# Maxima that run 14 fills ahead in place of 12, with the shifts transposed one group earlier

### What does this kernel compute?

```python
qkv = x @ W_attn.T + b_attn                 # q, k, v by heads; q and k times a position factor
att = einsum('bhqd,bhkd->bhqk', q, k) / sqrt(8)
att = softmax(where(causal, att, lowest))
y   = einsum('bhqk,bhkd->bhqd', att, v) @ W_proj.T + b_proj
x   = layernorm(x + y)
x   = layernorm(x + moe(x))                 # top 2 of 8 experts, 128 -> 512 -> 128, relu
```

### What does the change do?

AHEAD goes from 12 to 14, so the last two maxima fills of the next unit stand beside fills 24 and 25 (of 40) of this one and not beside 26 and 27; group 7 is fills 24 to 27. The job `mt+` moves from behind group 8 to behind group 7, and `otr0` (transposed outputs), or `k1+` in the second quarter, takes the place behind group 8. The split on GpSimd keeps its place at group 7.

```diff
-AHEAD = 12
+AHEAD = 14
@@ SIDE
-    [(2, "xt0-"), (3, "otr1-"), (4, "ont1-"), (5, "y1-"), (6, "rl0-"), (7, "otr0"), (8, "mt+"), (9, "xt1-"),
+    [(2, "xt0-"), (3, "otr1-"), (4, "ont1-"), (5, "y1-"), (6, "rl0-"), (7, "mt+"), (8, "otr0"), (9, "xt1-"),
      (11, "rk0-")],
-    [(0, "rl1-"), (2, "otr1-"), (4, "q0+"), (5, "k0+"), (6, "q1+"), (7, "k1+"), (8, "mt+"), (9, "otr0"),
+    [(0, "rl1-"), (2, "otr1-"), (4, "q0+"), (5, "k0+"), (6, "q1+"), (7, "mt+"), (8, "k1+"), (9, "otr0"),
      (11, "rk1-")],
-    [(2, "otr1-"), (7, "otr0"), (8, "mt+")],
-    [(2, "otr1-"), (4, "v0+"), (5, "v1+"), (7, "otr0"), (8, "mt+"), (9, "ont0"), (10, "y0")],
+    [(2, "otr1-"), (7, "mt+"), (8, "otr0")],
+    [(2, "otr1-"), (4, "v0+"), (5, "v1+"), (7, "mt+"), (8, "otr0"), (9, "ont0"), (10, "y0")],
```

### What did one profiled run look like?

One profiled execution on the slowest core, in us unless ns is written; L12 is line 12 of the kernel. 1 busy time (PEld: TensorE's weight loads), 2 busy tenths in 40 slices (PEclk: granted clock), 3 DMA queues, 4 the chain that ended last, 5 costly groups with the idle time before them and its releaser, 6 DMA issues. The chain is left out here.

```text
span 819.4 us, 17908 instructions
## 1 busy us (share of the span) xinstructions
PE 692.5 (85%) x5614; PEld 441.3 (54%) x5614; DVE 523.0 (64%) x1310; ACT 449.2 (55%) x942; POOL 301.9 (37%) x395
## 2 busy tenths in 40 slices
PE   3999999999999998999989899999512999999900
PEld 2655455555545564545545554533312999999900
DVE  5887888888988887898867998820440222222246
ACT  3026767666677665567756666766101555555415
POOL 6011242221235542123634221462260355555566
PEclk8559999999999997999979999986655999999965
DMA  3414115213304414021530420010144978777474
GB/s 100 78 30 85 51 32 74 55 28 67 94 4 94 88 31 94 28 66 28 93 77 22 88 67 3 8 32 14 42 140 144 299 232 225 226 228 228 121 183 125
DMA packets 64165, 76.35 MB, mean 93 GB/s; under 512 B 8125, under 2 KB 50879, under 8 KB 64080
## 3 DMA queue, kind: packets, MB, share of 16 engines
q1 hardware_dynamic: 54640, 63.66, 31.8%
q0 software_dynamic: 4544, 8.47, 3.3%
q10 hardware_dynamic: 4896, 3.15, 1.5%
HBM read 43.88 MB, written 14.76 MB: 72 GB/s over the span
## 5 line engine op out<-in xcount | busy, mean ns | idle before, releaser
L674 ACT ACTIVATE pt<-ring_exp 128x512 f32<-128x512 f32 (+2 forms) x640 | 320.3, 557 | 214.3 <-PE ring_exp L1064 210.8
L764 DVE TENSOR_REDUCE neg<-ring_max 128x1 f32<-128x512 f32 (+3 forms) x640 | 368.0, 630 | 60.8 <-PE ring_max L1048 44.0
L1043 PE MATMUL ring_max<-k_st,q_st 62*128 62x512 f32 (+3 forms) x768 | 269.7, 436 | 21.9 <-DVE neg L764 12.6
L1064 PE MATMUL ring_exp<-q_st,k_st 64*128 64x512 f32 (+3 forms) x768 | 248.0, 422 | 8.2 <-DMA q_st<-shift_t 3.3
L1043 PEld LDWEIGHTS ring_max<-k_st,q_st 62*128 62x128 f32 x768 | 135.7, 199 | 107.6 <-DVE neg L764 89.2
L1080 PE MATMUL o_bank<-pt,v_aug 128*32 128x512 f32 (+3 forms) x1536 | 173.6, 526 | 8.8 <-ACT o_t L682 3.9
L1064 PEld LDWEIGHTS ring_exp<-q_st,k_st 64*128 64x128 f32 x768 | 130.1, 194 | 73.0 <-ACT pt L674 45.7
L565 POOL TENSOR_SCALAR_AFFINE_SELECT pt<-pt 128x512 f32<-128x512 f32 x128 | 81.1, 635 | 208.0 <-ACT pt L674 207.5
L1048 PE MATMUL ring_max<-mask_r,mask_l 64*128 64x64 bf16 x1024 | 112.3, 203 | 0.0
L1325 POOL DMA_INDIRECT y_dram<-y_gated,dest_i x78 | 76.7, 983 | 82.5 <-DVE y_gated L1407 70.7
L1402 DVE TENSOR_TENSOR y_sum<-yp,w 128x256 f32<-128x256 f32 x39 | 16.6, 425 | 114.8 <-PE yp L1475 114.8
(11 more groups left out here) (132 smaller groups left out, 445.6 us busy)
## 6 DMA issues: line engine op xcount, KB each, us to landing
w<-in_w_all SPq DMA_DIRECT2D x39, 578.0 KB, 4.2
xin<-rows_dram SPq DMA_DIRECT2D x39, 130.0 KB, 2.8
rows<-x_dram SPq DMA_DIRECT2D x16, 256.0 KB, 3.3
q_st<-high SPq DMA_DIRECT2D x60, 64.0 KB
k_st<-high SPq DMA_DIRECT2D x60, 64.0 KB
q_st<-qk SPq DMA_DIRECT2D x60, 64.0 KB
k_st<-qk SPq DMA_DIRECT2D x60, 64.0 KB
x_res<-in_x SPq DMA_DIRECT2D x4, 512.0 KB, 3.9
```

The source lines that it names most:

```text
L674: act.activation(pt[:, slot, head_slice(heads), 0:w], ring_exp[(FILL0[g] + k) % RING_EXP][:, 0:len(heads) * w] .rearrange("p (h w) -> p h ...
L764: dve.tensor_reduce(neg[:, q % 2, piece, head_slice(heads), i], ring_max[n % RING_MAX][:, 0:len(heads) * w].rearrange("p (h w) -> p h w", ...
L1043: last = pe.matmul(out, q_st[rows, q, h // 2, P * i:P * (i + 1)], k_st[rows, q, h // 2, k0:k0 + w], start=True, stop=not diag)
L1064: last = pe.matmul(ring_exp[s % RING_EXP][:, place * w:(place + 1) * w], k_st[rows, q, h // 2, P * j:P * (j + 1)], q_st[rows, q, h // 2, q ...
```

### How long did it take before?

| | |
|---|---|
| time, median of three runs (lowest to highest) | 814.72 us (812.06 to 823.11) |
| the profiled execution's own time | 821.21 us |
| its span | 819.4 us |
| TensorE matmul busy | 692.5 us (85%) |
| VectorE busy | 523.0 us (64%) |
| ScalarE busy | 449.2 us (55%) |
| GpSimd busy | 301.9 us (37%) |
| mean granted clock of TensorE, share of full | 0.884 |

### Faster or slower?

Slower: a run takes 5.3% more time than it did.

The changed kernel took 859.89 us (857.43 to 872.11), against 817.57 us for the kernel before in the same comparison: 1.0528 times as long, with a 95% interval of 1.0466 to 1.059. That is some 43 us, and lies outside the predicted range.

A forecast was written before the change was run, and what follows sets the result against it. TensorE, working strictly in order, was taken to set the pace in the attention part. 815 us plus 15 of stalls, minus 3 gained, and a little for the clock gave 829 us, range 818 to 841.

The forecast's parts named there:

- the earlier maxima cost nothing: Next unit's maxima end two fills earlier, moving no arithmetic; units with nothing on GpSimd should not wait; no cost counted.
- A little for the clock: Stalls of TensorE risk stretches at a lower clock; a small, unsized addition to the sum.
- the stand in the second quarter: TensorE's transpose of the shifts waits some 3.1 us for GpSimd's split; three such units give 9.3 us.
- the stands behind the scatters: Third quarters and two fourth quarters: the transpose waits 1.2 us because GpSimd scatters before the split; together 6 us.
- the gain at the shift rows: Shift rows have longer to land, so at most TensorE's 3.3 us of waits for them come back.

### Why was the prediction wrong, and where it was right?

**The main cause.** The lead of 14 fills moves the seam between two units' maxima into the middle of group 7. There the last maxima fill of one unit and the first of the next, which share a PSUM buffer (40 fills over 3 buffers), have only two weight fills between them. TensorE stands 0.55 to 1.08 us at 14 seams until VectorE has read the buffer, with the products with the values and a weight fill queued behind, and its clock is low more often. With the lead of 14 alone, the transposition left in its old place, the kernel took 1.0529 times as long as before, the whole change 1.0528 times. With the lead of 14 and only the products with the values of group 7 moved into the seam, it took 1.0006 times as long. The same move on the kernel before changed nothing (0.9978). In the whole change this move gave back 21 of the 43 us (838.41 us), since there the transposition still stood; with GpSimd's third low part moved behind the split of the shifts as well, the kernel took 823.91 us.

**Wrong: that the earlier maxima cost nothing.** The prediction took the lead as a pure gain of slack: units with nothing on GpSimd "should not wait". I asked only who waits for the last maxima, and not what the next maxima wait for. Before, a job of the side bank, such as a transposition of outputs (0.65 us), and a weight fill covered the reduction; the change took the seam away from the group boundary where they stood. In the one unit that had no such job there, TensorE stood 0.56 us already before the change. This is the step that failed, and it made the size of the miss: 14 us were forecast and about 43 us measured, and with the seam mended the whole change took 838.41 us, which lies inside the predicted range of 818 to 841 us.

**Wrong in size: the clock.** "A little for the clock" was about two thirds of the growth in the middle of the kernel: 29.7 of 44.2 us are longer busy time on nearly as many matmuls, with the mean granted clock down from 0.97 to 0.91. With the lead of 14 alone it was 31.7 of 34.6 us. Read microsecond by microsecond there are 11 stretches at a low clock between the second and the last transposition after the change, and 5 before. The Trainium skill, page "TensorE: Matmul & The Clock Gate", section "A second HAM failure mode: psum-queue depth-cycling", tells of a kernel in which short idle spells of TensorE, from cycling PSUM buffers, made the clock swing between its two levels. The 11 low stretches against 5 here agree.

**Right: the stand in the second quarter.** The transposition moved ahead of a split that GpSimd can make only behind ScalarE's high part of group 7. 3.1 us was forecast, and 3.12, 3.03 and 3.03 us were measured. With the one low part that GpSimd makes from it moved behind the split, the kernel took 847.85 us and not 859.89 us, so the stands are worth about 12 us beside the stands at the seam; with the seam mended they were worth 14.5 us (838.41 and 823.91 us). They are the second cause.

**Half right: the stands behind the scatters.** 1.2 us in each of five units was forecast. In the changed kernel four of the five do not show: TensorE was already held at the seam and came to the transposition late. With the seam alone mended all five appear. With the low part moved as well they are 0.86 to 2.0 us, 6.1 us together, and the kernel is 1.1% slower than before.

**Wrong: the gain at the shift rows.** The 3.3 us of waits for the DMA of the shift rows were to come back. They were 4.1 us after. In the kernels with parts of the change or mends they ran from 0.8 us (the third low part moved) to 8.4 us (the lead of 14 alone, with the seam mended), in no order that follows the lead or the place of the transposition. The traces show where TensorE waits for these rows, but not which queued work delays them; that was not tried.

**What stays open.** The two mends do not act apart: the lead alone loses as much as the whole change, though mending the second-quarter stands in the whole change saves 12 us. The intervals, some 0.6 to 0.9% each way, leave room for a small part of that. Which stand sets off which fall of the clock was not isolated either: of the 11 low stretches two (from 173.2 and 289.2 us) begin within 2 us behind a seam with no other stand near, three (from 108.4, 255.2 and 405.4 us) in the second quarters' stands at the transposition, and six beside or behind other waits of TensorE of about 1 us or more. Even the lead of 14 with the seam mended had a clock of 0.92 in the middle, and its profile was 12 us longer there than before; outside that stretch it was 7 us shorter. Three of its nine low stretches begin within about 1 us of the end of a wait for the shift rows of 2.3 to 3.5 us, and the profiled execution, of 826.45 us, was one of the slower of ten.

### What carries over to other kernels?

When the number of fills in a round leaves a remainder of one over the number of buffers in their ring (here 40 over 3), the last fill of a round and the first of the next use the same buffer; look for where the seam falls, and keep enough other work of the in-order engine between them before a lead or a lag is shifted. A producer moved earlier also moves what comes after it: ask of each moved instruction both who waits for it and what it now waits for. Before a consumer is moved up on one in-order engine, read the place of its producer in the other engine's program, since an unrelated job ahead of it (here a low part, or a row of scatters) is then on the path.

### What did the hardware show that was not expected?

A stand of TensorE of under a microsecond was followed by a costly fall of the clock: in 171 to 173 us it ran 1.11 of 2 us, and in the 8 us behind that it was busy all the time at a mean granted clock of 0.57, so mostly at the lower of its two levels (1.2 of 2.4 GHz). Not each stand does this: behind six of the 14 seams (74.8, 141.2, 320.6, 437.4, 474.7 and 549.1 us), with 0.76 to 0.86 us each, no fall followed within five microseconds. Two low stretches of the kernel before, of 3.4 and 3.6 us (from 199.2 and 335.6 us), were 10.4 us long each after the change (from 210.8 and 361.0 us), where a stand at a seam lies at their start; that this stand made them longer is likely but was not isolated.
